# Sums by source: six row buffers on one queue, loop body of twelve groups

## What was changed

Six buffers instead of four for rows, indices and one-hots; one DMA of all 128 partitions for a group, issued by SyncE, instead of two halves by SyncE and ScalarE; ScalarE's part of this block is gone. Loops have bodies of twelve groups (17 rounds on SyncE and TensorE, 16 on VectorE with three steps ahead of it and twelve behind). The two banks and VectorE's order of work stay.

```diff
+UF, FI, RF = 12, NG // 12, 6
+class FlowGroup:
+    def __init__(self, eng, i, c, base=0):
...
+        self.n = hold((base + i) * UF + c)
+        self.h2, self.h6 = c % 2, c % RF
+        self.turn = (base + i) * (UF // RF) + c // RF
+        self.done, self.prev, self.back2, self.back4, self.back6 = (
+            self.n + k for k in (RF + 1, RF, RF - 1, RF - 3, RF - 5))
...
+def run_flow(eng, step, ahead, behind, base):
...
+    count = (NG - ahead - behind) // UF
+    for k in range(-ahead, behind):
+        step(of(0, k, False))
+    with eng.Fori(0, count) as i:
+        for u in range(UF):
+            step(of(i, behind + u, True))
+    for k in range(behind + UF * count, NG + behind):
+        step(of(0, k, False))
...
-            row = core.sb("a3_row", [P, 4, TG, ROW], F32, ectx)
-            rel = core.sb("a3_rel", [P, 4, TG], F32, ectx)
-            hot = core.sb("a3_hot", [P, 4, TG, 2 * AWIN], F32, ectx)
+            row = core.sb("a3_row", [P, RF, TG, ROW], F32, ectx)
+            rel = core.sb("a3_rel", [P, RF, TG], F32, ectx)
+            hot = core.sb("a3_hot", [P, RF, TG, 2 * AWIN], F32, ectx)
...
-                    run(eng, step, ahead, behind, base=eng.snap(p * IT))
+                    run_flow(eng, step, ahead, behind, eng.snap(p * FI))
...
-                    sp.wait_ge(S["sums"], k.back4)
-                    sp.dma_start(row[0:64, k.h4, :, :].rearrange("p j c -> p (j c)"),
-                                 rows[k.span(1), 0:64].rearrange("a p f -> (a p) f")).then_inc(in_[k.h4], 16)
+                    sp.wait_ge(S["sums"], k.back6)
+                    sp.dma_start(row[0:P, k.h6, :, :].rearrange("p j c -> p (j c)"),
+                                 rows[k.span(1), 0:P].rearrange("a p f -> (a p) f")).then_inc(in_[k.h6], 16)
...
-                    pe.wait_ge(in_[k.h4], k.landed(2))
+                    pe.wait_ge(in_[k.h6], k.landed(1))
                     pe.wait_ge(S["added"], k.back2)
...
-            @block.scalar
-            def _(act):
-                def step(at):
-                    k = at(0)
-
-                    act.wait_ge(S["sums"], k.back4)
-                    act.dma_start(row[64:P, k.h4, :, :].rearrange("p j c -> p (j c)"),
-                                  rows[k.span(1), 64:P].rearrange("a p f -> (a p) f")).then_inc(in_[k.h4], 16)
-
-                passes(act, step)
...
-                    dve.wait_ge(in_[k.h4], k.landed(2))
-
-                    dve.wait_ge(S["hot"], k.back4)
+                    dve.wait_ge(in_[k.h6], k.landed(1))
+
+                    dve.wait_ge(S["hot"], k.back6)
...
-                    run(dve, step, ahead=2, behind=1, base=dve.snap(p * IT))
+                    run_flow(dve, step, 2, 1, dve.snap(p * FI))
```

More of the change, by code:

```diff
@@ L135, in span, with landed, of, at @@
         return ds(self.at * size + offset, width)
+UF, FI, RF = 12, NG // 12, 6
+class FlowGroup:
+    def __init__(self, eng, i, c, base=0):
+        static = isinstance(i, int) and isinstance(base, int)
+        hold = (lambda v: v) if static else eng.snap
+        self.at = i * UF + c
+        self.n = hold((base + i) * UF + c)
[3 more added lines that the diff above has]
+            self.n + k for k in (RF + 1, RF, RF - 1, RF - 3, RF - 5))
+        self.fixed = isinstance(i, int)
+    def landed(self, k):
+        return self.turn * (16 * k) + 16 * k
+    def span(self, size):
+        if self.fixed:
+            return slice(self.at * size, self.at * size + size)
+        return ds(self.at * size, size)
+def run_flow(eng, step, ahead, behind, base):
+    def of(i, k, whole):
+        groups = {}
+        def at(d):
+            if d not in groups:
+                groups[d] = FlowGroup(eng, i, k + d, base) if whole or 0 <= k + d < NG else None
+            return groups[d]
+        return at
+    count = (NG - ahead - behind) // UF
[6 more added lines that the diff above has]
+        step(of(0, k, False))
 def run(eng, step, ahead=0, behind=0, base=0):
@@ L2282, in flow_sums @@
                                           "own")}
-    in_ = [core.sem(f"a3_loaded{h}") for h in range(4)]
+    in_ = [core.sem(f"a3_loaded{h}") for h in range(RF)]
     s_init, s_win, s_w = core.sem("a3_init"), core.sem("a3_windows"), core.sem("a3_weights")
@@ L2319, in _ @@
             def _(pe):
-                pe.sem_inc(S["sums"], CREDIT)
+                pe.sem_inc(S["sums"], RF)
                 def step(at):
@@ L2324, in step @@
                     pe.wait_ge(S["hot"], k.done)
-                    pe.wait_ge(in_[k.h4], k.landed(2))
+                    pe.wait_ge(in_[k.h6], k.landed(1))
                     pe.wait_ge(S["added"], k.back2)
                     for j in range(TG):
-                        last = nc.tensor.matmul(o[k.h2][:, 0:2 * AWIN], row[:, k.h4, j, 0:H],
-                                                hot[:, k.h4, j, :],
+                        last = nc.tensor.matmul(o[k.h2][:, 0:2 * AWIN], row[:, k.h6, j, 0:H],
+                                                hot[:, k.h6, j, :],
                                                 start=j == 0, stop=j == TG - 1)
@@ L2359, in _ @@
                 for n in ("rel", "hot", "added"):
-                    dve.sem_inc(S[n], CREDIT)
+                    dve.sem_inc(S[n], RF)
                 def relative(k):
-                    dve.wait_ge(in_[k.h4], k.landed(2))
-                    dve.wait_ge(S["hot"], k.back4)
-                    nc.vector.tensor_scalar(rel[:, k.h4, :], row[:, k.h4, :, H], a.baseB[:, k.span(1)], -1.0,
+                    dve.wait_ge(in_[k.h6], k.landed(1))
+                    dve.wait_ge(S["hot"], k.back6)
+                    nc.vector.tensor_scalar(rel[:, k.h6, :], row[:, k.h6, :, H], a.baseB[:, k.span(1)], -1.0,
                                             ALU.subtract, ALU.mult).then_inc(S["rel"], 1)
@@ L2370, in one_hots @@
                     dve.wait_ge(S["rel"], k.done)
-                    dve.wait_ge(S["sums"], k.back4)
-                    nc.vector.tensor_tensor(hot[:, k.h4], iota[:].unsqueeze(1).broadcast_to([P, TG, 2 * AWIN]),
-                                            rel[:, k.h4, :].unsqueeze(2).broadcast_to([P, TG, 2 * AWIN]),
+                    dve.wait_ge(S["sums"], k.back6)
+                    nc.vector.tensor_tensor(hot[:, k.h6], iota[:].unsqueeze(1).broadcast_to([P, TG, 2 * AWIN]),
+                                            rel[:, k.h6, :].unsqueeze(2).broadcast_to([P, TG, 2 * AWIN]),
                                             ALU.is_equal).then_inc(S["hot"], 1)
```

## The computation

```python
def direction(mask, w1, b1, g1, be1, w2, b2, g2, be2):
    attn = _masked_softmax(logits, mask[:, None])
    h = attn * flow_in
    h = _block(h, w1, b1, g1, be1)
    h = _block(h, w2, b2, g2, be2)
    h = jnp.where(mask[:, None], h, 0.0)
    return jax.ops.segment_sum(h, row, num_segments=n)   # <- these sums
flow_d2t = direction(row < col, ...)
flow_t2d = direction(row > col, ...)
flow_total = jnp.concatenate([flow_t2d, flow_d2t], axis=1)
```

## Where the time went without the edit

| | |
|---|---|
| median of 3 runs | 6765.67 us |
| the profiled execution | 6752.76 us, its span 6751.0 us |
| TensorE, VectorE, ScalarE, GpSimd busy over the span | 75%, 72%, 31%, 53% |
| DMA over the span | mean 85 GB/s |
| first and last load of `a_row` issued | 6312.7 and 6671.8 us |
| loads of `a_row` | 204 by SyncE and 204 by ScalarE, 132.0 KB each |

### Profiler output for the unedited kernel

How to read it: one execution, slowest core, us unless ns; L and a number is a source line. 1 busy time by engine, 2 the same in 40 slices (tenths; PEclk the granted TensorE clock), 3 DMA queues, 4 the chain that set the end, 5 groups by cost and what they waited for, 6 DMA issues and landing times. The chain is left out here.

```text
span 6751.0 us, 151143 instructions
## 1 busy us (share of the span) xinstructions
PE 5096.2 (75%) x39221; PEld 4322.6 (64%) x39221; DVE 4892.8 (72%) x17817; ACT 2126.4 (31%) x5377; POOL 3570.8 (53%) x3508
## 2 busy tenths in 40 slices
PE   3998999735555557677777727849999999999664
PEld 2777777524444444566666514549999999999553
DVE  4888888555555652677777567769999999999665
ACT  1000000110000000000000007838888888888200
POOL 1777777257777750577777400026666666666200
PEclk8999999866666666799999865579999999999898
DMA  1333333112222220122222213324444444444343
GB/s 52 86 87 85 87 88 86 29 49 62 62 63 63 63 49 5 52 66 66 66 66 66 41 52 88 84 76 129 129 128 128 128 128 128 129 128 129 110 154 97
DMA packets 405002, 571.18 MB, mean 85 GB/s; under 512 B 110481, under 2 KB 246218, under 8 KB 404830
## 3 DMA queue, kind: packets, MB, share of 16 engines
q1 hardware_dynamic: 244766, 287.21, 14.9%
q0 software_dynamic: 143872, 255.90, 13.8%
q10 hardware_dynamic: 16320, 27.59, 1.2%
HBM read 497.49 MB, written 72.78 MB: 84 GB/s over the span
## 5 line engine op out<-in xcount | busy, mean ns | idle before, releaser
L557 POOL DMA_INDIRECT e_rows<-table_dram,e_idx x1632 | 1597.8, 979 | 548.8 <-issue 507.1
L1997 POOL DMA_INDIRECT message_rows_dram<-x_row,x_pidx x816 | 846.8, 1038 | 690.0 <-ACT x_row L2091 489.9
L770 POOL DMA_INDIRECT e_rows<-table_dram,e_idx x816 | 818.9, 1004 | 248.4 <-issue 246.6
L2054 PE MATMUL bank<-x_w,x_hid 128*128 128x128 f32 x6528 | 831.9, 276 | 5.8 <-ACT x_hid L2099 5.8
L2054 PEld LDWEIGHTS bank<-x_w,x_hid 128*128 128x128 f32 x6528 | 811.8, 192 | 24.6 <-ACT x_hid L2099 6.3
L813 PE MATMUL bank<-e_rows,e_hot 128*128 128x160 f32 x1632 | 435.9, 437 | 514.1 <-DMA e_rows<-table_dram,e_idx 254.9
L627 PE MATMUL bank<-e_hot,e_prod_v 128*96 128x96 f32 x4896 | 790.2, 271 | 0.0
L622 PE MATMUL bank<-e_hot,e_prod_s 128*128 128x128 f32 x3264 | 718.8, 303 | 67.0 <-DVE l_acc_x L690 43.8
L577 ACT ACTIVATE e_hid<-bank 128x256 f32<-128x256 f32 x408 | 156.3, 383 | 1940.3 <-PE bank L600 1937.0
L669 DVE TENSOR_TENSOR e_prod_s<-bank,e_rows 128x128 f32<-128x128 f32 x1632 | 462.8, 284 | 360.5 <-DMA e_rows<-table_dram,e_idx 359.7
L813 PEld LDWEIGHTS bank<-e_rows,e_hot 128*128 128x128 f32 x1632 | 366.7, 287 | 551.7 <-issue 281.1
(11 more groups left out here) (400 smaller groups left out, 9907.9 us busy)
## 6 DMA issues: line engine op xcount, KB each, us to landing
x_ea<-in_attr64T SPq DMA_DIRECT2D x408, 128.0 KB
x_scaled<-attn_rows_dram SPq DMA_DIRECT2D x408, 128.0 KB
e_rows<-table_dram,e_idx POOLq DMA_INDIRECT x2448
a_row<-message_rows_dram ACTq DMA_DIRECT2D x204, 132.0 KB, 3.0
a_row<-message_rows_dram SPq DMA_DIRECT2D x204, 132.0 KB, 2.6
e_attr<-in_attr64T SPq DMA_DIRECT2D x408, 64.0 KB
g_wide<-low_rows_dram SPq DMA_DIRECT2D x204, 128.0 KB, 2.9
x_attn_wide<-attn_rows_dram SPq DMA_DIRECT2D x408, 64.0 KB
```

Source lines behind the costliest of these rows:

```text
L557: nc.gpsimd.indirect_dma_start(rows[:, k.h4, j, :], None, t.table, bass.IndirectOffsetOnAxis(ap=idx[:, k.h4, j:j + 1], axis=0)).then_inc(r ...
L770: nc.gpsimd.indirect_dma_start(rows[:, k.h4, j, :], None, t.table, bass.IndirectOffsetOnAxis(ap=idx[:, k.h4, j:j + 1], axis=0)).then_inc(r ...
L1997: nc.gpsimd.indirect_dma_start(a.rows, bass.IndirectOffsetOnAxis(ap=pidx[:, k.h2, j:j + 1], axis=0), row[:, k.h2, j, :], None).then_inc(se ...
L2054: nc.tensor.matmul(o[:, s * O:(s + 1) * O], hid[:, s, c, e], w2[:, s, c, :], start=(j % 2 == 0 and s == 0 and c == 0), stop=False, skip_gr ...
```

## Forecast, written ahead of the run

The prediction took load waits from four buffers to bound the row-sum stage at 1.77 us per group, then VectorE's step at 1.53 us. 204 groups save 49 us, less a few given back: 6719 us, range 6698 to 6755 us.

## Timing with the edit

Run time went down by 1.1%.

The changed kernel took 6697.77 us (median of 6 runs, 6680.67 to 6706.58), the kernel before 6769.5 us (median of 6 runs beside it): a ratio of 0.989, 95% interval 0.9873 to 0.9906. That is 71.7 us less, 1.1%.

What follows compares the result with a forecast made beforehand.

Steps and rivals of the forecast that it cites:

- one load latency and the work behind it: Row-sum stage: load latency (2.9 us) plus VectorE and TensorE work, some 5.3 us together, spread over three groups, giving 1.77 us.
- 0.5 us for the larger load: Row loads with six buffers: 0.5 us more for a double-size load on one queue still leaves about 1.2 us per group.
- a doubled issue: SyncE's load issue, 470 ns for half a group, may double and still fits in 1.48 us.
- The way to slower: Row loads: one queue at only 43% of the rate, load 1.97 us, about 6806 us; chance of slower by over 0.3% 0.09.
- VectorE's own step, taken as 1.48 us: Row-sum stage: with loads in time, one relative-index step follows the next after 1.48 us and sets the pace.
- a gap of 0.32 us: VectorE's step in the row-sum stage: 0.32 us of the 1.48 us is a gap that no load causes.
- the 1.53 that it made of this: Row-sum stage after the change: us per group, from VectorE's step of 1.48 us plus some 0.05 us.
- loop ends and other slips: Row-sum stage: some 0.05 us per group added for loop ends, now 17 instead of 51 on TensorE, and other slips.
- The 49 us: Saving forecast for the row-sum stage: 204 x (1.77 - 1.53) = 49 us, of which a few are given back.

## Afterwards

### Why the prediction was right in its cause and wrong in its size

**Main cause of the outcome.** The stage that sums the edge messages went from 365.0 to 287.0 us, because six buffers end VectorE's wait for loads: with bodies of twelve and two queues in both, four buffers gave a stage of 357.8 us with 122.6 us of waits for loads, six buffers one of 287.0 us with 1.7 us of waits. The longer body added to it only once the loads were out of the way: with four buffers it took 7.2 us off the stage, with six buffers bodies of six gave 303.6 us and bodies of twelve 287.0. Six buffers with bodies of four were not run; by the 0.98 us that a round's end cost there, 17 rounds more would give about 320 us. By that estimate some 45 of the 78.0 us come from the buffers and some 33 from the longer body on top of them.

**Right: what bounded the stage.** The prediction said that with four buffers one load latency and the work behind it (put at 5.3 us, which is three times the 1.77 us seen, not a sum of rows) is spread over three groups. With four buffers and a long body VectorE's steps came in threes, one long wait and two short, 5.11 us for three groups where it was read and 5.19 on average. With six buffers the chain is spread over five groups, about 5.11/5 = 1.02 us per group, less than VectorE's own step of 1.29 us, the time from one of its steps to the next inside a round; this last division is an estimate, and the trace shows only that the waits are gone.

**Right: the single queue costs the stage nothing.** The prediction allowed 0.5 us for the larger load and a doubled issue. A whole load of 264 KB lands in 3.0 us in the median, a half of 132 KB in 2.9 us; a whole load takes SyncE 333 ns to issue, less than the 469 of a half; and with the loads put back on two queues the stage took the same 287.0 us. The way to slower, one queue that draws at 43% of the rate, did not come about: the rows came at 194 GB/s on one queue and 195 on two. The Trainium skill, in "Trainium Kernel Development and Optimization", section Key Constraints, says that transfers issued from SyncE and ScalarE run on the same 16 DMA engines and that a second issuer saves only issue time; this case's traces agree as far as they reach: the stage took 287.0 us with one issuer and with two, at 194 and 195 GB/s, but with six buffers it waits for no more than two loads either way.

**Wrong: VectorE's own step, taken as 1.48 us, is 1.29 us.** This is the step that failed. The prediction took one interval of the kernel before, from 6449.14 to 6450.62 us, as the pace with loads in time, and a gap of 0.32 us in it as fixed. Measured are 1.38 us per group against the 1.53 that it made of this. The traces show what that interval was: the second step of a round. In the changed kernel the step at the round's end comes 1.87 us after the one ahead of it with a gap of 0.77 us, the next three take 1.43, 1.39 and 1.56 us, and then the step falls to 1.29 us with a gap of 0.20. In the kernel before, with four groups per round, no step was further than three from a round's end, so the quicker steps could not be seen. The step that the prediction started from shows it in hindsight: its gap of 0.77 us was put down to a load, but it is the same 0.77 us that a round's end shows where no load is late. The kernel before has it at 45 of the 49 places where one of VectorE's rounds follows another, every fourth group; two of them, as the first of these rows, are put down to VectorE itself:

```profile
6378.10 0.23 DVE L2366 TENSOR_SCALAR a_rel<-a_row,a_baseB 128x4 f32<-128x4 f32 x1 [0.77 <-DVE a_hot L2372]
...
6385.16 0.23 DVE L2366 TENSOR_SCALAR a_rel<-a_row,a_baseB 128x4 f32<-128x4 f32 x1 [0.77 <-DMA a_row<-message_rows_dram]
```

The other 43 make up 33 of the 114.7 us that were counted as waits for loads.

**Wrong with it: what the longer body is worth.** The prediction gave it a share of 0.05 us per group for "loop ends and other slips" on top of 1.48 us. It counted the ends on TensorE, 17 instead of 51, and none on VectorE. A round's end on VectorE costs about 0.98 us (16.6 us for 17 more rounds with bodies of six). With four groups per round and the loads in time the pace would be (1.87 + 1.43 + 1.39 + 1.56)/4 = 1.56 us, an estimate, close to the 1.53 us that was forecast: the forecast counted the six buffers, and left the twelve-group body out. Measured were 1.38 us per group with the ends in it. The difference, (1.53 - 1.38) x 203 = 30 us, is what the stage won beyond the forecast, 78.0 us against 49.

**Why the end fell just below the range.** The range was 6698 to 6755 us, the median 6697.77. The 49 us were too few by 29; the rest of the kernel moves by about as much, since the stage began anywhere from 6310.6 to 6337.8 us in the six profiled executions, and 25 us later in the profile after than before. So the profiled execution got 53.2 us shorter and the medians 71.7. That the median came out so near to the range is luck, as the stage itself was far from its forecast. The later start is there already at the last gather into `e_rows`, some 2500 us ahead of the stage and in code that both kernels share. The six runs of the changed kernel alone differ by 6706.58 - 6680.67 = 25.9 us, so chance could make it; the runs do not tell whether something in the new program has a part.

**The path at the round's end.** It is VectorE's end alone that counts: with TensorE's and SyncE's bodies cut to six and VectorE's kept at twelve the stage took 286.5 us. TensorE is busy for a slightly larger share than VectorE (81% and 79% from 6450 to 6550 us in the changed kernel), but it is TensorE that waits: 43.7 us for VectorE's sums from 6350 to 6600 us, while VectorE waits there for no matmul and no load. So TensorE and SyncE end their rounds in time that nobody waits for.

### What to carry to other kernels

Count over how many groups a load's round trip is spread, with the order of work of the engine that releases the buffers in it: four buffers here gave three groups, and two more buffers took out a wait of over 100 us. A pace read from one interval of a loop is that of its place in the round; read several rounds, look for a pattern with the period of the body, and distrust a gap put down to a load that is of the same length every round. When the engine that sets the pace has no wait for others left, the next thing to spread is its own round's end; here it paid on that engine only. The engine with the largest busy share need not be that engine: look at which one waits.

### What the runs showed of the hardware that was not expected

A load of all 128 partitions takes SyncE less time to issue than one of 64: 333 ns in the changed kernel against 469 with the loads back on two queues, in the median, for twice the bytes. The prediction had allowed for a doubling.

The end of a loop round on VectorE is not one delay but a tail of four steps: 0.58, 0.14, 0.10 and 0.27 us over the 1.29 us step, 1.09 us together. The last of them holds something that is not the round's end, as a body of twelve has a slower step six groups later too (1.38 us). The trace shows part of what the first consists of, in the rows of VectorE's instruction stream (DVEq), which do not count as busy. These are from the source views of the loop's line (L178) and of the line where each step reads the start of its window (L2422), from 6476.3 to 6479.6 us in the changed kernel:

```profile
L178 DVEq COMPARE_BRANCH  x1: 56/56/56, 6478.1 to 6478.1; - x1
L178 DVEq FUSED_REGOPS  x1: 74/74/74, 6478.4 to 6478.4; - x1
...
L2422 DVEq TENSOR_LOAD <-a_win x2: 303/310/316, 6476.8 to 6478.5; - x2
L2422 DVEq FUSED_REGOPS  x2: 190/190/190, 6477.2 to 6478.9; - x2
```

The branch takes 56 ns, but the next row of the stream starts some 0.3 us after the branch did, and only behind it comes the read of the window's start, with 190 ns of register work of its own. So the reads of these two steps are 6478.5 - 6476.8 = 1.7 us apart, where ordinary steps are 1.29. The kernel before has a branch row of 56 ns too, at 6447.8 us, ahead of the gap of 0.77 us that was put down to a load. What the other three steps of the tail consist of stays open.

The Trainium skill, in "Advanced Engine Details and Errata", section Control Flow Timing, puts a compare-and-branch at about 108 ns. The trace differs: its row has 56 ns, and 0.3 us pass from the start of the branch to the next row; for this kernel the measured times decide. A whole round's end, about 0.98 us, holds more than the branch.

The 1.29 us are not a floor either. Behind the loop, where the program has the steps written out, the same three VectorE instructions come every 1.10 us, without a gap:

```profile
6618.99 0.23 DVE L2402 TENSOR_SCALAR a_rel<-a_row,a_baseB 128x4 f32<-128x4 f32 x1
...
6620.09 0.23 DVE L2402 TENSOR_SCALAR a_rel<-a_row,a_baseB 128x4 f32<-128x4 f32 x1
```

So about 0.19 us of each step inside the loop, an estimate from these two, is not the work of the three instructions; no run tried to take it away.
